# Moving 128x512 products, a mask and a subtraction of a graph-attention kernel from VectorE to ScalarE and GpSimd

**Profile.** How to read it: one execution, slowest core, us unless ns; L and a number is a source line. 1 busy time by engine, 2 the same in 40 slices (tenths; PEclk the granted TensorE clock), 3 DMA queues, 4 the chain that set the end, 5 groups by cost and what they waited for, 6 DMA issues and landing times.

```text
span 2039.1 us, 25479 instructions
## 1 busy us (share of the span) xinstructions
PE 1911.1 (94%) x8196; PEld 1544.1 (76%) x8196; DVE 1722.2 (84%) x2939; ACT 959.4 (47%) x1376; POOL 1561.3 (77%) x1316
## 2 busy tenths in 40 slices
PE   0949989999999999999999999999999999999997
PEld 0427867887788877887788877888778888888886
DVE  7796999999979999899989999799989787643333
ACT  0315544645455454545445554544546454444442
POOL 0105877888788888887888878888888888888886
PEclk9979999999999999999999999999999999999999
DMA  9847989799998999999998999999998889989996
GB/s 357 303 159 221 306 268 265 205 314 291 317 270 230 332 296 320 227 281 305 313 288 218 325 288 324 245 253 329 300 263 202 230 221 234 232 218 235 231 232 174
DMA packets 150082, 541.45 MB, mean 266 GB/s; under 512 B 17088, under 2 KB 17600, under 8 KB 149952
## 3 DMA queue, kind: packets, MB, share of 16 engines
q1 hardware_dynamic: 113088, 405.59, 57.3%
q0 software_dynamic: 36864, 134.23, 34.5%
HBM read 405.54 MB, written 134.22 MB: 265 GB/s over the span
## 4 chain that ended last, share of the span: by engine, by line
PE 57%; DVE 37%; issue 3%; DMA 2%; POOL 0%; ACT 0%; POOLq 0%; SPq 0%; DVEq 0%; ACTq 0%
PE ps_y L337 14%; PE ps_y L338 14%; PE ps_y L339 14%; DVE low L621 6%; DVE o_sb L685 6%; DVE y_lo L678 5%; DVE xs L568 5%; DVE rest L630 5%; PE ps_out L361 4%; PE ps_out L363 4%; PE ps_out L362 4%; DVE work L600 3%; DVE adj_lo L638 2%; DMA stage<-x_time_dram 2%; DVE prob L634 1%
## 5 line engine op out<-in xcount | busy, mean ns | idle before, releaser
L530 POOL TENSOR_TENSOR o_sb<-o_sb,x_nat 128x512 f32<-128x512 f32 x512 | 660.9, 1327 | 294.1 <-DVE o_sb L685 217.4
L337 PE MATMUL ps_y<-adj_hi,xt_hi 128*128 128x512 f32 x2048 | 804.6, 393 | 26.9 <-DVE adj_lo L638 26.9
L338 PE MATMUL ps_y<-adj_lo,xt_hi 128*128 128x512 f32 x2048 | 800.1, 391 | 0.0
L339 PE MATMUL ps_y<-adj_hi,xt_lo 128*128 128x512 f32 x2048 | 799.8, 391 | 0.0
L520 POOL TENSOR_TENSOR xt_lo<-xt_in,xt_hi 128x512 fp32r<-128x512 f32 x512 | 680.8, 1367 | 75.5 <-ACT xt_hi L473 75.5
L685 DVE TENSOR_TENSOR o_sb<-ps_out,emb_sb 128x512 f32<-128x512 f32 x512 | 330.6, 687 | 267.0 <-PE ps_out L363 266.8
L486 ACT CAST y_hi<-ps_y 128x512 fp32r<-128x512 f32 x512 | 292.5, 584 | 479.0 <-PE ps_y L339 478.6
L337 PEld LDWEIGHTS ps_y<-adj_hi,xt_hi 128*128 128x128 f32 x2048 | 387.1, 189 | 112.3 <-DVE adj_lo L638 30.2
L338 PEld LDWEIGHTS ps_y<-adj_lo,xt_hi 128*128 128x128 f32 x2048 | 386.9, 189 | 81.6 <-issue 1.4
L339 PEld LDWEIGHTS ps_y<-adj_hi,xt_lo 128*128 128x128 f32 x2048 | 386.3, 189 | 81.0
L678 DVE TENSOR_TENSOR y_lo<-ps_y,y_hi 128x512 fp32r<-128x512 f32 x512 | 328.0, 683 | 7.6 <-ACT y_hi L486 7.6
(11 more groups left out here) (89 smaller groups left out, 1116.8 us busy)
## 6 DMA issues: line engine op xcount, KB each, us to landing
xt_in<-xt_dram SPq DMA_DIRECT2D x256, 512.0 KB, 4.7
x_nat<-x_dram POOLq DMA_DIRECT2D x256, 512.0 KB, 7.9
out_dram<-o_sb SPq DMA_DIRECT2D x256, 512.0 KB, 5.1
stage<-x_time_dram SPq DMA_DIRECT2D x224, 512.0 KB, 8.2
stage<-x_dram SPq DMA_DIRECT2D x32, 512.0 KB, 4.4
cw_sb<-cw_dram SPq DMA_DIRECT2D x1, 1024.0 KB, 8.1
cwa_sb<-cwa_dram SPq DMA_DIRECT2D x1, 1024.0 KB, 10.3
memT_sb<-mem_t_dram SPq DMA_DIRECT2D x1, 256.0 KB, 5.6
```

Of the source, the lines that this page charges most:

```text
L337: nc.tensor.matmul(o, xt_hi[:, g % XS, s, i, :], hi, start=i == 0, stop=False)
L338: nc.tensor.matmul(o, xt_hi[:, g % XS, s, i, :], lo, start=False, stop=False)
L339: last = nc.tensor.matmul(o, xt_lo[:, g % XS, s, i, :], hi, start=False, stop=i == NT - 1)
L530: nc.gpsimd.tensor_tensor(o_sb[:, g % OB, s, :], o_sb[:, g % OB, s, :], x_nat[:, g % XN, s, :], ALU.add).then_inc(row_done, 1)
```

**Starting point.**

| what | value |
|---|---|
| median of 3 runs | 2040.93 us (2040.88 to 2043.72) |
| the profiled execution, its own time | 2040.88 us |
| its span in the profile | 2039.1 us |
| PE busy, share of the span | 1911.1 us, 94% |
| DVE busy | 1722.2 us, 84% |
| POOL busy | 1561.3 us, 77% |
| ACT busy | 959.4 us, 47% |
| chain of waits that ended last, by engine | PE 57%, DVE 37%, issue 3%, DMA 2% |

**Computes.**

```python
xw = einsum('bcnt,dc->bdnt', x, W_w) + W_b
h = transpose(xw, (0, 3, 2, 1)).sum(time)                   # b, n, c
e = h @ a_vec[:c] + transpose(h @ a_vec[c:])                # b, n, n
adj1 = softmax(relu(einsum('btnc,mc->bnm', x_in, memory) * scale))
adj2 = softmax(relu(einsum('bnc,bmc->bnm', h, h) * scale))
adj_f = stack([adj1, adj2]) @ fc_w[0] + fc_b[0]
adj_w = softmax(e * cw + adj_f * cwa)
adj = adj_w * mask_of_top_k(adj_w, k=int(512 * 0.8))        # row by row
xh = einsum('bcnt,bnm->bcmt', xw, adj)
out = (conv_w @ (theta.T @ xh) + conv_b) * emb + x
```

**Patch.** The weighted sum of the two softmaxes, once one DVE instruction after one of ScalarE, becomes two scalings on ScalarE and a sum on GpSimd, and the product with cwa goes from DVE to GpSimd. The mask, once one DVE instruction (compare and multiply), becomes a sign and a relu on ScalarE, which turn the marked tile into ones and zeros, and a product on GpSimd. The low part of the adjacency goes from DVE to GpSimd. The pieces move by a few half-steps: MASK starts up to two half-steps earlier and has one stage more, and the chain that makes a tile has one stage less.

```diff
+MIDDLE = 1.5
...
-MASK = [31, 32, 60, 61]
+MASK = [29, 30, 58, 59]
...
-MASK_1 = [38, 39, 59, 60]
+MASK_1 = [38, 39, 58, 59]
...
-            def scale_second(a, i):
-                act.wait_ge(coef_ready, a * NT + i + 1)
-                w = work[:, i % WB, 1, :]
-                nc.scalar.activation(w, w, ACT.Identity, bias=fc_sb[:, 2:3], scale=coef[:, i, 1:2]).then_inc(second_ready, 1)
+            def scale_both(a, i):
+                act.wait_ge(coef_ready, 2 * (a * NT + i + 1))
+                w0, w1 = work[:, i % WB, 0, :], work[:, i % WB, 1, :]
+                nc.scalar.mul(w0, w0, coef[:, i, 0:1])
+                nc.scalar.activation(w1, w1, ACT.Identity, bias=fc_sb[:, 2:3], scale=coef[:, i, 1:2]).then_inc(second_ready, 1)
...
+
+            def find_kept(a, i):
+                act.wait_ge(marked, a * NT + i + 1)
+                nc.scalar.activation(rest[:, i, :], rest[:, i, :], ACT.Sign, bias=middle[:, 0:1]).then_inc(act_step, 1)
+                act.wait_ge(act_step, a * NT + i + 1)
+                nc.scalar.activation(rest[:, i, :], rest[:, i, :], ACT.Relu).then_inc(kept_ready, 1)
...
                 for a, i in making(b, u, 5):
-                    scale_second(a, i)
-                for a, i in making(b, u, 9):
+                    scale_both(a, i)
+                for a, i in making(b, u, 8):
                     row_exp(a, i)
-                for a, i in making(b, u, 11):
+                for a, i in making(b, u, 10):
                     normalise(a, i)
-                for a, i in masking(b, u, 1):
+                for a, i in masking(b, u, 0):
+                    find_kept(a, i)
+                for a, i in masking(b, u, 2):
...
             def add_logits(a, i):
-                pool.wait_ge(attn_ready, a * NT + i + 1)
-                nc.gpsimd.tensor_tensor(prob[:, i, :], prob[:, i, :], work[:, i % WB, 0, :], ALU.add).then_inc(logit_sum, 1)
+                w0, w1 = work[:, i % WB, 0, :], work[:, i % WB, 1, :]
+                pool.wait_ge(second_ready, a * NT + i + 1)
+                nc.gpsimd.tensor_tensor(w0, w0, w1, ALU.add).then_inc(pool_step, 1)
+                steps[0] += 1
+                pool.wait_ge(pool_step, steps[0])
+                nc.gpsimd.tensor_tensor(w0, w0, cwa_sb[:, i, :], ALU.mult).then_inc(pool_step, 1)
+                steps[0] += 1
+                pool.wait_ge(pool_step, steps[0])
+                pool.wait_ge(first_ready, a * NT + i + 1)
+                nc.gpsimd.tensor_tensor(prob[:, i, :], prob[:, i, :], w0, ALU.add).then_inc(logit_sum, 1)
+
+            def apply_mask(a, i):
+                pool.wait_ge(kept_ready, a * NT + i + 1)
+                nc.gpsimd.tensor_tensor(prob[:, i, :], prob[:, i, :], rest[:, i, :], ALU.mult).then_inc(masked, 1)
+
+            def low_adj(a, i):
+                pool.wait_ge(ahi_ready, a * NT + i + 1)
+                nc.gpsimd.tensor_tensor(adj_lo[:, a % 2, i, :], prob[:, i, :], adj_hi[:, a % 2, i, :], ALU.subtract).then_inc(alo_ready, 1)
 
             def side(b, u):
-                for a, i in making(b, u, 7):
+                for a, i in making(b, u, 6):
                     add_logits(a, i)
+                for a, i in masking(b, u, 1):
+                    apply_mask(a, i)
+                for a, i in masking(b, u, 3):
+                    low_adj(a, i)
...
-                step(V.tensor_scalar(coef[:, i, 0:1], coef[:, i, 0:1], fc_sb[:, 0:1], None, ALU.mult))
+                V.tensor_scalar(coef[:, i, 0:1], coef[:, i, 0:1], fc_sb[:, 0:1], None, ALU.mult).then_inc(coef_ready, 1)
                 V.tensor_scalar(coef[:, i, 1:2], coef[:, i, 1:2], fc_sb[:, 1:2], None, ALU.mult).then_inc(coef_ready, 1)
...
-                step(V.scalar_tensor_tensor(prob[:, i, :], e_row[:, :], wh1[:, i:i + 1], cw_sb[:, i, :], ALU.add, ALU.mult))
-
-            def attention(a, i):
-                w0, w1 = work[:, i % WB, 0, :], work[:, i % WB, 1, :]
-                dve.wait_ge(second_ready, a * NT + i + 1)
-                dve.wait_ge(coef_ready, a * NT + i + 1)
-                after(step(V.scalar_tensor_tensor(w0, w0, coef[:, i, 0:1], w1, ALU.mult, ALU.add)))
-                V.tensor_tensor(w0, w0, cwa_sb[:, i, :], ALU.mult).then_inc(attn_ready, 1)
+                V.scalar_tensor_tensor(prob[:, i, :], e_row[:, :], wh1[:, i:i + 1], cw_sb[:, i, :], ALU.add, ALU.mult).then_inc(first_ready, 1)
...
-                replaced[a, i, n] = step(V.match_replace(rest[:, i, :], low8[:, i, :], values, MARK))
-
-            def apply_mask(a, i):
-                after(replaced[a, i, ROUNDS - 1])
-                V.scalar_tensor_tensor(prob[:, i, :], rest[:, i, :], MARK, prob[:, i, :], ALU.is_gt, ALU.mult).then_inc(masked, 1)
-
-            def low_adj(a, i):
-                dve.wait_ge(ahi_ready, a * NT + i + 1)
-                V.tensor_tensor(adj_lo[:, a % 2, i, :], prob[:, i, :], adj_hi[:, a % 2, i, :], ALU.subtract).then_inc(alo_ready, 1)
+                replacing = V.match_replace(rest[:, i, :], low8[:, i, :], values, MARK)
+                if n == ROUNDS - 1:
+                    replacing.then_inc(marked, 1)
+                else:
+                    replaced[a, i, n] = step(replacing)
...
-                for a, i in making(b, u, 6):
-                    attention(a, i)
-                for a, i in making(b, u, 8):
+                for a, i in making(b, u, 7):
                     row_max(a, i)
-                for a, i in making(b, u, 10):
+                for a, i in making(b, u, 9):
                     row_reciprocal(a, i)
-                for a, i in masking(b, u, 0):
-                    apply_mask(a, i)
-                for a, i in masking(b, u, 2):
-                    low_adj(a, i)
...
+            V.memset(middle[:, :], MIDDLE).then_inc(pre_sb, 1)
```

More of the change, by code:

```diff
@@ L129, in build @@
         a_sb = sb("a_sb", [P, 2])
+        middle = sb("middle", [P, 1])
         fc_sb = sb("fc_sb", [P, 3])
@@ L180, in build @@
         second_ready = sem("second_ready")
-        attn_ready = sem("attn_ready")
+        first_ready = sem("first_ready")
         logit_sum = sem("logit_sum")
@@ L186, in build @@
         prob_ready = sem("prob_ready")
+        marked = sem("marked")
+        kept_ready = sem("kept_ready")
         masked = sem("masked")
+        pool_step = sem("pool_step")
+        act_step = sem("act_step")
         ahi_ready = sem("ahi_ready")
@@ L272, in _ @@
             nc.tensor.matmul(ps_adj[:, 0, 0:P], wb_sb[:, 0:1].to_broadcast([P, P]), mixT[:, :], start=True, stop=True).then_inc(pre, 1)
-            pe.wait_ge(pre_sb, 7)
+            pe.wait_ge(pre_sb, 8)
             def project_h(r):
@@ L396, in _ @@
             nc.scalar.copy(pb_split[:, 0, :], pb_row[:, :]).then_inc(pre_sb, 1)
-            act.wait_ge(pre_sb, 7)
+            act.wait_ge(pre_sb, 8)
             def take_h(r):
@@ L506, in _ @@
             x_flat = x.rearrange("b q c k n -> (b q) c k n")
+            steps = [0]
             def add_logits(a, i):
-                pool.wait_ge(attn_ready, a * NT + i + 1)
-                nc.gpsimd.tensor_tensor(prob[:, i, :], prob[:, i, :], work[:, i % WB, 0, :], ALU.add).then_inc(logit_sum, 1)
+                w0, w1 = work[:, i % WB, 0, :], work[:, i % WB, 1, :]
[14 more added lines that the diff above has]
+                nc.gpsimd.tensor_tensor(adj_lo[:, a % 2, i, :], prob[:, i, :], adj_hi[:, a % 2, i, :], ALU.subtract).then_inc(alo_ready, 1)
             def side(b, u):
-                for a, i in making(b, u, 7):
+                for a, i in making(b, u, 6):
                     add_logits(a, i)
+                for a, i in masking(b, u, 1):
+                    apply_mask(a, i)
+                for a, i in masking(b, u, 3):
+                    low_adj(a, i)
             def split_x(g):
```

**After the run.** Run time went up by 1.2%.

The change made the kernel slower. Its median is 2065.4 us over 4 runs (2063.84 to 2067.74), against 2040.91 us before: a ratio of 1.0125, with a 95% interval of 1.0108 to 1.0142. The profiled execution took 2066.6 us, with a span of 2064.8 us.

A forecast was written before the change was run, and what follows sets the result against it. The prediction took TensorE (PE) and DVE to bound the kernel together. It summed -8 us at the start, -6 in each of the first six batches and +21 for seven batch changes to -23 us: 2018 us, range 1988 to 2052.

The forecast's parts named there:

- the gain in the batches: In each of the first six batches, relieving DVE was to return 6 us; nothing in the last two.
- the waits at the batch changes: At each of seven batch changes, PE was to wait a new 3 us as adj_lo now comes from GpSimd: +21 us.
- the time before the first batch: PE's 24.9 us wait for adj_lo behind a full DVE was to shrink by 8 us.
- PE and DVE bound the kernel together: In a middle batch, DVE slows PE's products from 0.227 to 0.233 us each, costing about 6 us.
- GpSimd level with PE: Per batch, GpSimd was to reach 218 to 228 us with 21.5 us of added work, against PE's 227 to 230.
- The other side that was named: GpSimd's 228 us a batch plus waits reach 240 us in seven batches: about 2063 us; chance of slower 0.22.
- The 206.2 us that the prediction took as DVE's work: Work the change takes from DVE over the kernel, 25.8 us a batch, four times what it needs.

**Why the prediction was wrong.**

The prediction was 2018 us, faster; the kernel took 2065.4 us. **The main cause of the measured outcome is that the weighted sum of the two softmaxes, its product with cwa and the addition to the first term became three GpSimd operations per tile, where only the addition was one before.** With two of the three left out, and all else that the change brought kept, the kernel took 1999.69 us, about 66 us less than after the change. With the weighted sum and its product put back on DVE it took 2032.54 us, 33 us less, which is more than the whole loss of 24.5 us. These operations pile up in GpSimd's ordered list just before a batch change. There they delay two things: adj_lo, the low part of the adjacency, for which PE waits, and the sum itself, for which DVE waits while it has PE's results to scale.

The forecast added up three terms, and all three failed: the gain in the batches (-36 us forecast, -17.1 measured), the waits at the batch changes (+21 and +38.8), and the time before the first batch (-8 and +4.2). The first is the largest miss, 18.9 us.

- **PE and DVE bound the kernel together, and DVE costs a middle batch about 6 us: right.** With the two operations left out, the steps away from the batch changes took 37.9 us less than before, 5.0 to 8.4 us in each of the first six batches and nothing in the last two; six times 6 is 36.
- **That gain is collected in each of the first six batches: wrong, and this is the step that failed.** The forecast took the 36 us because DVE would have less work, and had no term for DVE's wait for GpSimd. DVE was busy for 185.5 us less, but it stood 96.1 us for GpSimd's sum, 2.7 us before, and since it works in order it scaled PE's results late: PE waited 12.2 us, in eight places, for results just behind such a wait, and in none with the two operations left out. The steps away from the batch changes returned 17.1 us.
- **A new wait of 3 us at seven batch changes: right in kind, too small.** There were six such changes, since no further tiles are begun at the last one; the first step of the eighth batch stayed at 9.5 us. They cost 30.8 us in their first steps and 8.0 us in the two steps before the changes, 38.8 us in all instead of 21. Of the 30.8 us, 18.7 are more waiting of PE for adj_lo (47.9 - 27.2 = 20.7 us behind the first batch, 26.9 - 24.9 = 2.0 us before). In the change into the sixth batch PE stood 3.7 us, and then ran ten products 0.43 us apart instead of 0.23 (granted clock 0.50, the 1.2 GHz level), 2 us more: nearly the whole difference of that step, 16.2 against 10.0 us. The forecast had no term for the clock.
- **8 us back before the first batch: wrong in sign.** It cost 4.2 us. PE waited 27.2 us there, 24.9 us before. Each tile's sum now took three GpSimd operations of 1.27 us in a row, with DVE idle 2.0 to 3.0 us behind them, and from the end of DVE's last mark to the end of the last adj_lo it was 5.8 us instead of 2.6.
- **GpSimd level with PE: near in amount, and misread.** The other side that was named, GpSimd's work and waits as the new bound at 2063 us, has nearly the measured time but not its cause, so that it is near by luck. After the change GpSimd was idle for 18 to 26 of 236 us in two stretches of the steady part. Its work alone did not set the time; it was late within a batch: with the same operations in another order, the mask products ahead of the sums, the kernel took 2050.68 us, 15 us less. Nor did its wait for x, as the next paragraph shows.

The chain of waits of the kernel after leads elsewhere: its largest single item was the landing of x, 16% of the span. With the load issued earlier GpSimd's wait for x fell from 121.6 to 7.1 us and the time did not fall, at 2068.41 us: GpSimd waited for DVE's results instead. That wait was slack.

One thing stays open. The list with the mask products first returned all that the first steps had lost, 34.6 us, but lost 16.9 us elsewhere. DVE's wait for the sum grew there from 96.1 to 116.4 us, and PE's wait for DVE's scaled results from 20.8 to 36.2 us, so that most of this loss went the same way, through DVE. Whether GpSimd's list has an order in which neither the sum nor adj_lo comes late, or its amount of work forbids one, no run shows.

**What to carry to other kernels.**

Work that is moved off a full engine returns less than it took if that engine must then wait, in order, for the result: count the hand-over back as well as the work taken away. For an engine with work in bursts, look at its list in the few steps before each deadline, not at its share of the whole, and put what the bounding engine needs first ahead of the rest. And an item that tops the chain of waits is a candidate only; take that wait away once before building on it.

**What the runs showed of the hardware.**

- In these traces a DVE operation with two operands in SBUF was held up beside GpSimd's 128x512 operations. Before the change the subtraction for adj_lo took from 0.68 to 5.05 us on DVE (median 1.55), with the low part put back on DVE up to 6.05 us. Each DVE operation over 3 us, 13 in the first trace and 14 in the second, ended while GpSimd issued the load of x. Of the 80 operations on two SBUF operands in a tile that took under 0.8 us before the change, 77 overlapped none of GpSimd's. DVE's product of a PSUM operand with one SBUF operand took 0.67 to 0.69 us throughout in the second trace. The 206.2 us that the prediction took as DVE's work were thus in good part waiting: 128 operations at 0.7 us, near the shortest of each kind, are about 90 us, an estimate. The Trainium skill, page "SBUF — State Buffer", section "Who interferes with whom", states that a DVE instruction with two SBUF inputs contends with a GpSimd instruction that reads SBUF, and that the pair of ports they share is an exclusive lock. The trace agrees, and shows more: DVE did not get its turn after the first GpSimd operation, but during one subtraction of 6.04 us it stood until five of them, back to back, were done.
- A wait of PE of 3.7 us in two pieces went with a stretch of 6.8 us at the lower clock, which began within the wait, so that the wait cost about half as much again. In the whole trace after the change, the short stretches at half clock between 200 and 2000 us add up to 44.4 us, against 23.9 us before.
